# Moving the attention stacks of a fused four-layer kernel in whole transfers instead of halves

### What is the reference?

```python
# a: softmax over a band of 128 keys
scores = jnp.einsum('bhnre,bhnse->bhnrs', qb, kc) / np.float32(np.sqrt(E))
attn = jax.nn.softmax(jnp.where(mask, scores, -1e30), axis=-1)
# s (and l, with a gate): chunks of 128 tokens
A = jnp.einsum('bhce,bhde->bhcd', qi, ki) * tril
num = jnp.einsum('bhce,bhef->bhcf', qi, S) + jnp.einsum('bhcd,bhdf->bhcf', A, vi)
o = num / (den[..., None] + 1e-06)
```

### What was edited?

For `a`, `s` and `l` each group is moved once, over all 512 tokens (256 runs of 1024 bytes, 256 KB), after the parts of both halves are there. Both waits for the stack wait for these six transfers. `f` keeps its halves.

```diff
         def stack(eng, a, hf, groups):
-            c = half(hf)
-            if a in ("a", "s") and hf == 0:
+            if a in ("a", "s"):
                 eng.wait_ge(S("zero_" + a), 2)
+            c = half(hf) if a == "f" else slice(0, L)
             for g in groups:
...
+        def stack_halves(a):
+            return range(HALVES) if a == "f" else (1,)
+
         def wait_stacked(eng, a, hf):
-            eng.wait_ge(S(a + f".stacked{hf}"), 16 * len(BY_SYNC))
-            eng.wait_ge(S(a + f".stacked{hf}_too"), 16 * len(BY_GPSIMD))
+            h = hf if a == "f" else 1
+            eng.wait_ge(S(a + f".stacked{h}"), 16 * len(BY_SYNC))
+            eng.wait_ge(S(a + f".stacked{h}_too"), 16 * len(BY_GPSIMD))
...
-            for hf in range(HALVES):
+            for hf in stack_halves("a"):
                 stack(sp, "a", hf, BY_SYNC)
```

More of the change, by code:

```diff
@@ L1752, in _ @@
                          ).then_inc(S("ones_in"), 16)
-            for hf in range(HALVES):
+            for hf in stack_halves("a"):
                 stack(sp, "a", hf, BY_SYNC)
             sync_max(sp, "a")
-            for hf in range(HALVES):
+            for hf in stack_halves("s"):
                 stack(sp, "s", hf, BY_SYNC)
-            for hf in range(HALVES):
+            for hf in stack_halves("l"):
                 stack(sp, "l", hf, BY_SYNC)
@@ L1969, in _ @@
         def _(sp):
-            for hf in range(HALVES):
+            for hf in stack_halves("f"):
                 stack(sp, "f", hf, BY_SYNC)
```

### What did one profiled run look like?

The page is one execution under the profiler, slowest core; times in us unless marked ns, Lnnn a source line. Parts: engine busy times, 40 slices in busy tenths (PEclk is TensorE's granted clock), DMA queues, the critical chain, the costliest instruction groups (busy, mean ns, idle before and its releaser), DMA issues. The chain is left out here.

```text
span 449.7 us, 6561 instructions; the slowest of 8 cores (441.1 to 449.7 us)
## 1 busy us (share of the span) xinstructions
PE 360.5 (80%) x2458; PEld 199.2 (44%) x2458; DVE 227.3 (51%) x622; ACT 153.0 (34%) x315; POOL 97.4 (22%) x173
## 2 busy tenths in 40 slices
PE   3764997539989999987459978959799359998995
PEld 2432564325656433353236533313464114556773
DVE  5815563116753643455337493446676047725433
ACT  6230675201233612253002252124154005765650
POOL 7445556001011400023010250010423102121001
PEclk9998799856999999999579698988799969998999
DMA  7185004965100000005651090000001710000000
GB/s 204 19 82 46 3 5 54 215 115 159 57 0 1 1 0 0 1 1 64 52 86 50 26 354 23 1 1 0 0 1 22 70 13 4 5 2 0 1 1 12
DMA packets 12149, 19.72 MB, mean 44 GB/s; under 512 B 1806, under 2 KB 10046, under 8 KB 11605
## 3 DMA queue, kind: packets, MB, share of 16 engines
q1 hardware_dynamic: 9331, 6.42, 11.8%
q0 software_dynamic: 2496, 12.81, 11.0%
q10 hardware_dynamic: 290, 0.07, 0.1%
HBM read 13.18 MB, written 0.13 MB: 30 GB/s over the span
## 5 line engine op out<-in xcount | busy, mean ns | idle before, releaser
L528 PE MATMUL PS<-CB 128*128 128x512 bf16 x230 | 64.8, 415 | 17.6 <-DMA QK_A<-PARTS 11.8
L516 POOL TENSOR_TENSOR small<-small 128x2 f32<-128x2 f32 (+1 forms) x22 | 15.3, 708 | 151.2 <-DVE small L493 83.2
L970 ACT ACTIVATE PR<-PS 128x512 f32<-128x512 f32 x64 | 37.6, 595 | 26.8 <-PE PS L956 20.1
L528 PEld LDWEIGHTS PS<-CB 128*128 128x128 bf16 x230 | 23.9, 106 | 45.3 <-issue 23.6
L1102 PE MATMUL PS<-QK_S 128*128 128x128 bf16 x128 | 15.0, 259 | 22.2 <-DMA QK_S<-PARTS 21.6
L897 DVE TENSOR_REDUCE MX<-PS 128x1 f32<-128x512 f32 x32 | 21.3, 688 | 22.8 <-PE PS L874 22.1
L1448 DVE TENSOR_TENSOR PR<-PR,PS 128x512 f32<-128x512 f32 x23 | 15.7, 688 | 33.8 <-PE PS L1377 33.6
L1182 DVE TENSOR_TENSOR PR<-PS,CF 128x512 f32<-128x512 f32 x32 | 21.1, 684 | 20.4 <-PE PS L1102 20.4
L890 DVE CUSTOM_DVE_ANT_0 MASKED<-PS,CB 128x256 bf16<-128x256 f32 (+1 forms) x64 | 21.4, 388 | 18.6 <-PE PS L870 14.0
L1412 ACT ACTIVATE PR<-PS 128x512 f32<-128x512 f32 x23 | 13.7, 598 | 35.0 <-PE PS L1368 35.0
L1102 PEld LDWEIGHTS PS<-QK_S 128*128 128x128 bf16 x128 | 9.3, 113 | 30.1 <-issue 27.5
(11 more groups left out here) (292 smaller groups left out, 741.6 us busy)
## 6 DMA issues: line engine op xcount, KB each, us to landing
QK_S<-in_inL POOLq DMA_DIRECT2D x1, 2176.0 KB, 10.4
EARLY<-in_downL POOLq DMA_DIRECT2D x1, 2176.0 KB, 15.4
QK_S<-PARTS SPq DMA_DIRECT2D x16, 128.0 KB
EARLY<-in_inL POOLq DMA_DIRECT2D x1, 1792.0 KB, 16.7
into_L<-in_inL POOLq DMA_DIRECT2D x1, 1152.0 KB, 6.5
QK_A<-BIG SPq DMA_DIRECT2D x8, 128.0 KB
QK_S<-PARTS POOLq DMA_DIRECT2D x8, 128.0 KB, 8.1
wall_L<-in_wL SPq DMA_DIRECT2D x1, 905.5 KB, 9.6
```

The costliest lines, as they stand in the source:

```text
L528: pe.matmul(bank(b), cb("ident"), cb("mask_k"), start=True, stop=True, skip_group_check=True)
L970: act.activation(PR[:, n % 8, :], bank(3 + n % 2), ACT.Exp, scale=SCALE).then_inc(S(a + ".exp"), 1)
```

### How fast was the old version?

| what | value |
| --- | --- |
| median of 3 runs | 458.98 us (451.2 to 460.48) |
| the profiled execution, its own time | 451.5 us |
| its span on the slowest core (core 7) | 449.7 us |
| spans of the 8 cores | 441.1 to 449.7 us |
| mean granted TensorE clock, median of the dies | 0.906 and 0.901 |
| TensorE busy | 360.5 us (80%) |
| VectorE, ScalarE, GpSimd busy | 51%, 34%, 22% |
| queue q1 (hardware), packets and bytes | 9331, 6.42 MB |
| queue q0 (software), packets and bytes | 2496, 12.81 MB |

### What did the forecast say?

TensorE's three restarts were taken to wait for all six whole transfers to land: first attention 0 to +1 us, second 0 to -3, third 219 to 221 against 220; total -1 us, 453 us with run spread, 80% range 445 to 461.

### What happened to the run time?

The kernel now needs 6.0% more time.

| | before | after |
| --- | --- | --- |
| median of all runs | 458.48 us (10 runs, 450.65 to 460.81) | 480.66 us (9 runs, 478.49 to 481.39) |
| ratio, over the runs whose two dies ran alike | | 1.0595, 95% interval 1.0398 to 1.0791 |
| profiled execution, its own time | 451.5 us | 478.87 us |
| its span on core 7 | 449.7 us | 464.8 us |
| TensorE restarts, median of the 8 cores (the first at its first score matmul) | 33.5, 96.2, 219.5 us | 47.2, 112.1, 245.1 us |

The kernel became slower by some 22 us, 4.8% by the medians.

A forecast was written before the change was run, and what follows sets the result against it.

The forecast's parts named there:

- no change that counts: Whole kernel: about -1 us in total, 453 us; within 2% had chance 0.78.
- fewer packets save: First three attentions: 1536 packets of 1024 bytes instead of 3072 of 512 in each, and six issues fewer.
- the later issue costs: Third attention: first issue moves from 204.1 to about 206.9 us, as the first half waits for the second half's parts.
- the landing time of the whole stack: Third attention: all six whole transfers land between 219 and 221 us, where the first half landed at 220.
- 11.0 us of work: Stack transfers of an attention: 96 packets of 1024 bytes an engine, at 115 ns each, make 11.0 us.
- an estimated 115 ns: Stack transfers: time of one 1024-byte packet, from 80 ns a packet plus 35 ns for 512 more bytes.
- with 1 to 3 us of gaps: Third attention: time added to the 11.0 us of transfers from 206.9 us, giving a landing between 219 and 221.
- The 80 ns for 512 bytes: Third attention, 203 to 220 us: 1053 KB, some 2060 packets, in 10.3 us busy, so 80 ns a packet.
- The 35 ns for 512 more bytes: Added time per larger packet, from expert loads at 260 GB/s over a share of 1.11, 14.6 GB/s an engine.
- The rival towards slower: Packet time goes with bytes (160 ns): 15.4 us an attention, restarts 4 to 5 us later, about 466 us; slower by over 2%: 0.09.
- The second attention: Its restart: all parts ready before the issue, nothing delayed, 11.0 us of work against about 10.7; 0 to -3 us.

### Why was the prediction wrong?

The measured outcome is 22 us slower, 480.7 against 458.5 us; "no change that counts" (453 us) was forecast. The main cause: TensorE now begins each of the three attentions when all 1.5 MB of the stack have landed, where half of it was enough. With that wait as the only edit, the same transfers and packets as before, the kernel took 479.1 us against 460.1; the whole change took 480.7 against 458.5. The rest nearly cancels: issuing late, with the half wait kept, cost 8.5 us alone and 7.0 us on top of the full wait (486.2 against 479.1); six whole transfers in place of twelve halves then gave back 5.5 (480.7 against 486.2). Taken each against the kernel before in its own runs, the parts are 19.0, 5.7 and -2.5 us. They add up to the 22.2 because each step starts where the one ahead of it ended; the sum is no check of its own.

Point by point:

- The prediction held that TensorE waits for the stacks at three restarts, and for the first half only, and that what counts is when all six whole transfers land; that was right. So was the direction of each part: fewer packets save, the later issue costs.
- The step that failed is the landing time of the whole stack: the prediction set "11.0 us of work" (96 packets of 1024 bytes on each of 16 engines at an estimated 115 ns) from 206.9 us, "with 1 to 3 us of gaps", against the landing of the first half at 220. The work itself was undersized: both queues used (0.398 + 0.191) x 24 = 14.1 us of the 16 engines in the third attention, not 11.0, and SyncE's queue 149 ns for each 1024 bytes, not 115. The 80 ns for 512 bytes, from which the 115 was built, had counted GpSimd's bytes as 512-byte packets too, though they go in packets of 4096; SyncE's own took 94 ns. The 35 ns for 512 more bytes had been taken from weight loads, whose stretch moved 260 GB/s; here 512 more bytes cost 149 - 94 = 55 ns. The gaps were the larger error: the transfers took about 24 us from the first issue at 219.8 to the restart at 244.4, so some 10 us of engine time stood unused, not 1 to 3. The restart came 22.6 us after the last part was made; before it came after 11.2.
- Behind it lay a wrong assumption, that the 16 engines stay filled to the end. The kernel before already showed that they don't: behind its restart, from 220 to 228 us, the second half ran on at 51 and 50 GB/s and shares of 0.63 and 0.66. Nothing waited for that tail, so it cost nothing there; the change put it in front of TensorE. An average share over a stretch that had started with two queues running was used where the slow end counted, and the packets were divided over 16 engines where only about half of the engine time was in use.
- The Trainium skill ("DMA: Bandwidth & Descriptors", section "Why a DMA increments its semaphore by 16 and not by 1") says that a transfer is spread over the largest number of engines, up to 16, that divides the slowest dimension of both its sides, and that on the hardware queue these are the lowest-numbered ones. By that rule 8 partitions on one side and 128 on the other give 8 engines. The trace names no engine, so no run here shows it outright. Its counts fit: SyncE's eight transfers in the third attention of the kernel before left 2112 packets, 8 x 256 of 512 bytes and 8 more for each transfer. The tail's shares fit less well. In the changed kernel they are 0.53 and 0.57, in the kernel before 0.63 and 0.66, above the 0.50 of eight engines; but a share adds up the time of packets that overlap, and it reads 1.11 in a stretch of the weight loads.
- The rival towards slower had a packet's time go with its bytes, and 466 us. That was nearer: it had 15.4 us of full engines an attention against the measured 14.1, but again no gaps, so its restarts were to come 4 to 5 us later where the first came 13.7 later, and it fell 15 us short. It shared the 0.09 given to slower by over 2%, though its condition was close to what a run shows: with half waits and late issue the first half, 1536 runs of 512 bytes, was there at 37.9 us, and the whole stack in 1408 longer runs at 47.2.
- The second attention was forecast to gain 0 to 3 us because nothing is delayed there. The restart moved from 96.2 to 112.1 us, 2.2 us more than the first attention had moved (13.7). The first one's scores then ran faster than before and gave 5 us back (last first-pass score at 74.6 against 66.0 us, +8.6), so the second attention itself lost about 7 us.
- What came back, the prediction had not counted: with all bytes there, no stack traffic is left beside the work behind the restart. TensorE's waits for the small transfers of the row maxima fell from 8.3 to 6.0 us in total, the first of them from 5.7 to 1.1. In the third attention its waits for ScalarE, which itself waited for the second half, fell from 5.5 us (4.7 of it in one) to 0.7. The three restarts lost about 14, 7 and 10 us, 31 in all, and some 9 of it was given back. On core 7 the third restart came 24.4 us later, but the last matmul group of that attention that waits for ScalarE only 17.5 (264.4 against 246.9 us); the granted clock behind the restart was higher too, 0.84 from 244 to 261 us against 0.75 from 220 to 243.
- That SyncE's queue alone is the limit, which the tail suggests, fell as well. With one of its four groups given to GpSimd the first restart stayed at 47.6 us (47.2 with the change) and the kernel at 478.7. GpSimd's queue then ended last instead: from 40 to 44 us it used 51.8% of the engines and SyncE's 1.1%, where in the changed kernel SyncE's used 44.4% and GpSimd's 8.0%. The Trainium skill ("DMA: Bandwidth & Descriptors", section "Issuing engines are not separate DMA queues") has transfers of all issuing engines run on the same 16 engines; this run agrees. What holds either queue to about half of the engine time at the end was not isolated; a stack with 16 or more partitions to a group would test the number of engines.

### What carries over to other kernels?

Before merging transfers, ask how much of the data the consumer needs to start: a split that looks like mere overhead may be what hides half of the bytes. Cost a merged transfer by the rate at the end of its flight, read from stretches in which it runs alone, and not by the average share of a stretch in which several overlap. Halving packets saves less than half when a packet of twice the size takes 1.6 times as long (149 against 94 ns here).

### What did the runs show of the hardware?

- SBUF-to-SBUF copies into 8 partitions gain from larger packets, but less than in proportion: for 1.05 MB SyncE's queue used 12.0 us of 16 engines in packets of 512 bytes and 9.6 us in packets of 1024 and 2048, 20% less. With each whole transfer cut in two, so that only the packets became smaller, the kernel took 494.6 us against 480.7. GpSimd's queue moved the same 0.53 MB in 320 and 288 packets whichever the run's length, 128 of them of 4096 bytes in both kernels.
- The order of equal transfers mattered: with late issue and full wait, two pieces of one group in a row gave 494.6 us, all first pieces ahead of all second ones 486.2 (34.5 and 24.7 above the kernel before in the runs beside each). The packets on SyncE's queue took 111 against 88 ns. The reason stays open.
- Two queues do not always share the engines evenly: beside GpSimd's first transfer SyncE's queue used 57.2% of the engine time, beside its second 13.1%, while GpSimd's used 44.2% and 40.0%.
- The idle time before a restart also costs clock. In the last 12 us before the restart at 244.4 the granted clock stood at 0.50, the lower level (1.2 GHz), and the matmuls behind it began there (0.61 us for four of 128 columns, 0.40 once the clock was up). The kernel before began its third attention at 0.50 too, after 8.9 us of idle time, so this cost is not new with the change.
